# Row maxima added to the stacked queries by identity matmuls, with key scores seven steps behind

**Profile.** How to read it: one execution, slowest core, us unless ns; L and a number is a source line. 1 busy time by engine, 2 the same in 40 slices (tenths; PEclk the granted TensorE clock), 3 DMA queues, 4 the chain that set the end, 5 groups by cost and what they waited for, 6 DMA issues and landing times.

```text
span 144.4 us, 3215 instructions
## 1 busy us (share of the span) xinstructions
PE 123.2 (85%) x1133; PEld 75.8 (53%) x1134; DVE 118.1 (82%) x303; ACT 80.0 (55%) x176; POOL 44.1 (31%) x85
## 2 busy tenths in 40 slices
PE   5699888558958979996996999999999994999961
PEld 2256675333223324432452546457896984797861
DVE  6467797879999897996999497665899989998972
ACT  3035713930158868895986788983545651555600
POOL 8351002026240201202040325334445641664620
PEclk9999999999999999999999999999999999999999
DMA  4999508653770033200000000000000000010001
GB/s 124 356 343 359 140 6 158 133 88 62 141 146 13 4 66 50 41 9 0 5 0 11 0 5 5 0 0 2 2 0 0 5 0 0 0 36 2 0 5 36
DMA packets 8255, 8.49 MB, mean 59 GB/s; under 512 B 808, under 2 KB 6320, under 8 KB 8240
## 3 DMA queue, kind: packets, MB, share of 16 engines
q1 hardware_dynamic: 7952, 7.47, 21.5%
q10 hardware_dynamic: 288, 0.82, 1.8%
HBM read 4.75 MB, written 0.26 MB: 35 GB/s over the span
## 4 chain that ended last, share of the span: by engine, by line
PE 42%; DVE 29%; DMA 11%; ACT 7%; issue 6%; POOL 1%; SPq 0%; DVEq 0%; ACTq 0%; POOLq 0%
PE ps L1039 9%; DMA qst<-nmp 7%; PE ps L1054 6%; PE ps L1057 5%; DVE m L761 5%; PE ps L1012 4%; PE ps L1073 4%; PE ps L996 4%; DVE big L742 4%; DVE big L723 4%; DVE xbo L753 3%; ACT pT L465 3%; DMA xs<-x 3%; DMA qst<-qparts 2%; DVE stats L534 2%
## 5 line engine op out<-in xcount | busy, mean ns | idle before, releaser
L761 DVE TENSOR_REDUCE m<-ps 128x2 f32<-128x1024 f32 x32 | 38.0, 1219 | 3.2 <-PE ps L996 2.8
L465 ACT ACTIVATE pT<-ps 128x512 f32<-128x512 f32 x64 | 34.5, 590 | 9.5 <-PE ps L1012 9.3
L315 POOL TENSOR_TENSOR big<-big 128x256 f32<-128x256 f32 x32 | 25.1, 783 | 30.8 <-DVE big L726 30.8
L996 PE MATMUL ps<-kst,qst 64*128 64x512 bf16 x64 | 18.1, 382 | 5.2 <-DMA qst<-nmp 3.3
L1054 PE MATMUL ps<-xnT,wexp 128*128 128x256 f32 x64 | 20.2, 397 | 1.7 <-DVE big L723 1.7
L1039 PE MATMUL ps<-pT,vaug 128*32 128x256 f32 x256 | 20.4, 391 | 0.0
L498 ACT ACTIVATE big<-ps,bup 128x256 f32<-128x256 f32 x32 | 15.0, 468 | 9.3 <-PE ps L1057 8.9
L1012 PE MATMUL ps<-qst,kst 64*128 64x256 bf16 x128 | 18.9, 273 | 0.6 <-DMA qst<-nmp 0.4
L487 ACT ACTIVATE big<-big 128x256 f32<-128x256 f32 x32 | 13.3, 415 | 10.8 <-DVE big L723 10.0
L1057 PE MATMUL ps<-xnT,wexp 128*128 128x256 f32 x64 | 19.0, 379 | 0.0
L1073 PE MATMUL ps<-wexp,big 128*128 128x128 f32 x128 | 17.2, 279 | 1.4 <-DVE xbo L753 1.3
(11 more groups left out here) (130 smaller groups left out, 149.1 us busy)
## 6 DMA issues: line engine op xcount, KB each, us to landing
wexp<-gu SPq DMA_DIRECT2D x1, 2048.0 KB, 11.2
kst<-kparts SPq DMA_DIRECT2D x16, 128.0 KB, 3.2
qst<-qparts SPq DMA_DIRECT2D x16, 64.0 KB, 2.5
ctx_sb<-ctxT ACTq DMA_DIRECT2D x1, 512.0 KB, 5.0
w<-pack SPq DMA_DIRECT2D x1, 412.0 KB, 5.4
w<-pack ACTq DMA_DIRECT2D x1, 290.0 KB, 3.7
xs<-x SPq DMA_DIRECT2D x2, 128.0 KB, 4.6
out<-xbo SPq DMA_DIRECT2D x2, 128.0 KB, 1.8
```

The lines of the kernel that those rows point to most:

```text
L315: nc.gpsimd.tensor_tensor(gu3[:, n % 2, :], g1[:, n % 2, :], u3[:, n % 2, :], ALU.mult).then_inc(gu3_ready, 1)
L465: nc.scalar.activation(pT2[:, g % RING, 1 - k:4:2, :], psb(4 + k).rearrange("p (j q) -> p j q", j=2), ACT.Exp, scale=float(HD2) ** -0.5).t ...
L761: nc.vector.tensor_reduce(m2[:, qt, 2 * pair:2 * pair + 2], ps[:, s2_bank(g):s2_bank(g) + 2, :], AX.X, ALU.max, negate=True).then_inc(m2_r ...
L996: last = mm(psb(s2_bank(g) + s), qst[half, pair, b, qt * P:(qt + 1) * P], kst[half, pair, b * SK:(b + 1) * SK], start=True, stop=True)
```

**Old kernel.**

| what | before |
|---|---|
| time, median of 3 runs (lowest to highest) | 146.59 us (145.29 to 148.58) |
| the profiled execution: its own time, its span | 146.27 us, 144.4 us |
| PE busy | 123.2 us, 85% of the span |
| DVE busy | 118.1 us, 82% |
| ACT busy | 80.0 us, 55% |
| GpSimd busy | 44.1 us, 31% |
| chain of waits: PE, DVE, DMA, ACT, issue | 42%, 29%, 11%, 7%, 6% |
| of it the transfer of the maxima (DMA qst<-nmp) | 7% |
| DVE row maxima (L761), 32 times | 38.0 us, 1219 ns each |
| ACT exponentials (L465), 64 times | 34.5 us, 590 ns each |

**Reference program.**

```python
N_HEAD = 16
qp, kp, vp = q @ Wq.T, k @ Wk.T, v @ Wv.T
qh = qp.reshape(b, lq, N_HEAD, -1).transpose(0, 2, 1, 3)     # head size 8
kh = kp.reshape(b, lv, N_HEAD, -1).transpose(0, 2, 1, 3)
vh = vp.reshape(b, lv, N_HEAD, -1).transpose(0, 2, 1, 3)
scores = jnp.einsum('bhqd,bhkd->bhqk', qh, kh) / jnp.sqrt(jnp.float32(d))
p = jax.nn.softmax(scores, axis=-1)
attn = jnp.einsum('bhqk,bhkd->bhqd', p, vh)
return attn.transpose(0, 2, 1, 3).reshape(b, lq, -1) @ Wo.T
```

**Patch.** Each part of the split maxima now lies in `nmq` with a column for each of the eight slots, zero but for the slots of the maxima. PE copies the unit's stacked queries into bank 7 with an identity matmul over 512 columns, and four more identity matmuls add the transposed maxima to them; ACT copies the whole bank back into `qst`. The eight transfers of the maxima are gone, with `nmp`. Key scores lag by seven steps in place of eight; background steps move by one, and ten expert chunks in place of eleven lie in the steps. The wait for `x1_ready` moves from the first key scores to the first weighted values. The order of the remaining transfers is the keys, then the queries, of each sequence.

```diff
-LAG2 = 8
+LAG2 = 7
-        nmq = sb("nmq", [P, 2, 2, 2, HD2, 2], bf16)
-        nmp = sb("nmp", [4 * HD2, 2, S], bf16)
+        nmq = sb("nmq", [P, 2, 2, 2, 2, HD2, SLOTS], bf16)
...
-        BACKGROUND = {9: ("xn2", 1), 11: ("q2", 1), 27: ("o2T", 0), 28: ("y2", 0), 31: ("xn3", 0), 32: ("router", 0), 35: ("cwT", 0), 36: ("bias", 0)}
+        BACKGROUND = {9: ("xn2", 1), 11: ("q2", 1), 26: ("o2T", 0), 27: ("y2", 0), 30: ("xn3", 0), 31: ("router", 0), 35: ("cwT", 0), 36: ("bias", 0)}
...
-        chunk_at = {**{FFN_FROM + n: n for n in range(NC * AHEAD)}, **{40: 8, 41: 9, 43: 10}}
+        chunk_at = {**{FFN_FROM + n: n for n in range(NC * AHEAD)}, **{40: 8, 42: 9}}
...
-        LATE = {11: ("o2T", 1), 12: ("y2", 1), 15: ("xn3", 1), 19: ("router", 1), 23: ("cwT", 1), 25: ("bias", 1)}
+        LATE = {10: ("o2T", 1), 11: ("y2", 1), 14: ("xn3", 1), 18: ("router", 1), 22: ("cwT", 1), 24: ("bias", 1)}
...
-            def stack_maxima(u):
-                b, quad = unit(u)
-                sp.wait_ge(m7_read, use["maxima", u] + 1)
-                sp.dma_start(qst[TERMS:P:SLOTS, 2 * quad:2 * quad + 2, b, :], nmp[:, u % 2, :]).then_inc(d_nm[u], 16)
...
             def max_rows(u):
                 act.wait_ge(m7_full, use["maxima", u] + 1)
-                if u >= 2:
-                    act.wait_ge(d_nm[u - 2], 16)
-                nc.scalar.activation(nmp[:, u % 2, :], ps[0:4 * HD2, M7, 0:S], ACT.Copy).then_inc(m7_read, 1)
+                b, quad = unit(u)
+                nc.scalar.activation(qst[:, 2 * quad:2 * quad + 2, b, :], psb(M7).rearrange("p (g q) -> p g q", g=2), ACT.Copy).then_inc(m7_read, 1)
...
                 if kind == "maxima":
                     pe.wait_ge(nmq_ready, b + 1)
-                    last = [mm(ps[0:4 * HD2, M7, j * P:(j + 1) * P], nmq[:, b % 2, j, :, :, :].rearrange("p s j g -> p (s j g)"), identb,
-                               start=True, stop=True) for j in two][-1]
+                    bb, quad = unit(b)
+                    mm(psb(M7), identb, qst[:, 2 * quad:2 * quad + 2, bb, :], start=True, stop=False)
+                    for gg in two:
+                        for j in two:
+                            last = mm(ps[:, M7, gg * S + j * P:gg * S + (j + 1) * P], nmq[:, b % 2, j, gg, :, :, :].rearrange("p s j t -> p (s j t)"), identb,
+                                      start=False, stop=(gg == 1 and j == 1))
...
                 if keys and (g - LAG2) % 4 == 0:
-                    pe.wait_ge(d_nm[(g - LAG2) // 4], 16)
+                    pe.wait_ge(m7_read, use["maxima", (g - LAG2) // 4] + 1)
```

More of the change, by code:

```diff
@@ L170, in build @@
         d_qst = [sem(f"d_qst{k}") for k in range(B * NPAIR)]
-        d_nm = [sem(f"d_nm{u}") for u in range(UNITS)]
         d_out = sem("d_out")
@@ L264, in stack_queries @@
                     sp.dma_start(qst[:, pair, b, :], qparts[2 * pair * HD2:2 * (pair + 1) * HD2, :, b * S:(b + 1) * S]).then_inc(d_qst[b * NPAIR + pair], 16)
-            def stack_maxima(u):
-                b, quad = unit(u)
-                sp.wait_ge(m7_read, use["maxima", u] + 1)
-                sp.dma_start(qst[TERMS:P:SLOTS, 2 * quad:2 * quad + 2, b, :], nmp[:, u % 2, :]).then_inc(d_nm[u], 16)
             stack_keys(0, range(NPAIR))
             stack_queries(0, range(NPAIR))
[L274 to L284, removed]
+            stack_keys(1, range(NPAIR))
+            stack_queries(1, range(NPAIR))
             for b in range(B):
@@ L293, in split_max @@
             b, quad = unit(u)
-            m = m2[:, 2 * b:2 * b + 2, 4 * quad:4 * quad + 4].rearrange("p i (g s) -> p i s g", s=2)
+            m = m2[:, 2 * b:2 * b + 2, 4 * quad:4 * quad + 4].rearrange("p i (g s) -> p i g s", s=2)
             k = u % 2
@@ L300, in split_max @@
                 pool.wait_ge(m7_full, use["maxima", u - 2] + 1)
-            nc.gpsimd.tensor_copy(nmq[:, k, :, :, 0, :], m).then_inc(pchain, 1)
+            part = lambda t: nmq[:, k, :, :, :, t, TERMS]
+            nc.gpsimd.tensor_copy(part(0), m).then_inc(pchain, 1)
             pool.wait_ge(pchain, 3 * u + 1)
-            nc.gpsimd.tensor_tensor(nmr[:, :, :, :], m, nmq[:, k, :, :, 0, :], ALU.subtract).then_inc(pchain, 1)
+            nc.gpsimd.tensor_tensor(nmr[:, :, :, :], m, part(0), ALU.subtract).then_inc(pchain, 1)
             pool.wait_ge(pchain, 3 * u + 2)
-            nc.gpsimd.tensor_copy(nmq[:, k, :, :, 1, :], nmr[:, :, :, :]).then_inc(pchain, 1)
+            nc.gpsimd.tensor_copy(part(1), nmr[:, :, :, :]).then_inc(pchain, 1)
             pool.wait_ge(pchain, 3 * u + 3)
-            nc.gpsimd.tensor_tensor(nmq[:, k, :, :, 2, :], nmr[:, :, :, :], nmq[:, k, :, :, 1, :], ALU.subtract).then_inc(nmq_ready, 1)
+            nc.gpsimd.tensor_tensor(part(2), nmr[:, :, :, :], part(1), ALU.subtract).then_inc(nmq_ready, 1)
         def gate_times_up(pool, n):
@@ L321, in _ @@
             nc.gpsimd.memset(qparts[:, TERMS:SLOTS, :].rearrange("p a b -> p (a b)").bitcast(fp32), 0.0).then_inc(ones_ready, 1)
-            nc.gpsimd.memset(nmq[:, :, :, :, :, :].rearrange("p a b c d e -> p (a b c d e)").bitcast(fp32), 0.0).then_inc(ones_ready, 1)
+            nc.gpsimd.memset(nmq[:, :, :, :, :, :, :].rearrange("p a b c d e f -> p (a b c d e f)").bitcast(fp32), 0.0).then_inc(ones_ready, 1)
             nc.gpsimd.memset(vaug[:, NKT:, :, :], 0.0).then_inc(vaug_clear, 1)
@@ L1008, in key_heads @@
                 else:
-                    pe.wait_ge(x1_ready, B)
                     pe.wait_ge(k32_ready, 1)
@@ L1032, in weighted_values @@
                 step = g % 4
+                if g == 0:
+                    pe.wait_ge(x1_ready, B)
                 if step == 0 and g >= 4:
```

**Effect.** Slower: a run takes 4.8% more time than it did.

The kernel after took 155.65 us (median of 10 runs, 152.26 to 157.26), the kernel before 146.53 us (median of 10 runs beside them): slower. The ratio is 1.0475, with a 95% interval of 1.0373 to 1.0577. This ratio leaves the most disturbed runs out, and for the kernel after it rests on its runs at the highest granted TensorE clock, so it is smaller than the ratio of the medians, 1.062. The profiled execution took 157.06 us, with a span of 155.3 us and a mean clock of 0.945; that of before had 1.00.

A forecast was written before the change was run, and what follows sets the result against it. DVE was taken to pace these steps. Plus 2.3 us over five units and 0.9 at the last maxima, less 1.2 for the shorter lag, gave plus 2, taken as 1.2: 147.8 us, 80% range 143.3 to 151.3.

The forecast's parts named there:

- the transfer's removal would bring little: Steps between about 42 and 79 us: waits of 5.1 us (transfer) and 2.5 us (ACT's copy) go, little reaches the end.
- the maxima wait behind DVE's read of the outputs: Bank 7 with lag 7: PE waits 0.5 us before the next unit's maxima, DVE idles some 1.1 us, units take 6.5.
- five units at plus 0.45 us: Units of the split maxima: each about 6.5 us, 0.45 more, which over five units makes plus 2.3 us.
- DVE's background work would fill some of the bubbles: DVE's idle gaps in the units: background work fills some, so the sum of plus 2 us was taken as 1.2.
- 3.15 us forecast before the deductions: Added waits for the maxima: plus 2.3 us over five units and about 0.9 at the last maxima, behind the router's work.
- the shorter lag gives back a step, 1.2 us: Key scores at lag seven: about one step fewer, 1.2 us given back.
- The strongest way to the slower side: DVE a whole reduction (1.24 us) behind at its read in most units: about 151 us; slower by over 2% had 0.34.

**Why the prediction was wrong.**

The main cause of the measured outcome is the order of the users of PSUM bank 7. With the lag of seven the transposes of the heads' outputs stand directly ahead of the next unit's maxima on PE; the maxima wait for DVE's read of the outputs, and DVE then waits for the row heads behind the maxima. With nothing but the output transposes (and the background steps behind them) put one step later, the changed kernel took 147.96 us in place of 155.65 us. A fall of PE's granted clock is the second, smaller cause. Sixteen filler matmuls, whose results nobody reads, in PE's idle time took 2.0 us off the median of the changed kernel (153.62 us, four runs only), and 2.7 us off the one with the order put back (145.31 us).

Point by point:

- The forecast was 147.8 us, between 143.3 and 151.3 us, with no clear change as the likeliest outcome. Measured were 155.65 us against 146.53 us.
- That the transfer's removal would bring little because DVE paces these steps: borne out in the total. With the lag of eight and the old places of the steps the identity matmuls took 146.20 us against 146.77 us for the kernel before, timed beside it. The reason does not hold: before the change PE was the busier of the two between 54 and 78 us, with 22.11 us against DVE's 20.75 us.

```profile
54.00:78.00 24.00, 22.11 (x246) 9.93 (x246) 20.75 (x31) 19.43 (x41) 3.86 (x17) 1.00 0.10 18
```

  With the order put back and the fillers in, a unit takes 5.70 us with PE busy throughout and DVE busy for 5.05 us, against some 6.05 us before, so PE then paces it.
- That the maxima wait behind DVE's read of the outputs: this was the right mechanism, and in plain units (those without background work) nearly the right size of the waits. Forecast were 0.5 us of waiting on PE, 1.1 us of idle time on DVE and units of 6.5 us; the trace has 0.56, 1.25 and 6.70 us.
- The step that failed is the one that turned this into a sum: five units at plus 0.45 us, and less than that because DVE's background work would fill some of the bubbles. In two of the three stretches with background work it does the opposite: DVE's read of the outputs is still later. Ahead of the seventh unit's maxima the changed kernel has, with the norm (L530) and a reduction (L745) between the transposes and the read:

```profile
82.90 0.44 PE L939 MATMUL ps<-w,oq 128*128 128x128 f32 x2
82.95 0.59 DVE L530 TENSOR_SCALAR xn<-x,mv,rstd 128x128 f32<-128x128 f32 x2
83.46 1.22 DVE L745 TENSOR_REDUCE m<-ps 128x2 f32<-128x1024 f32 x1
84.59 0.20 DVE L697 RECIPROCAL rs<-ps 128x8 f32<-128x8 f32 x1
84.82 0.23 DVE L698 TENSOR_TENSOR xs<-ps,rs 128x64 f32<-128x64 f32 x1
```

  The read ends 1.71 us after the transposes, where it ends 0.49 us after them in a plain unit. What this costs is seen with the fillers in, where the clock is 1.00 from 30 to 78 us, as the distance from the start of one unit's maxima to the next. The last two columns differ in nothing but the order and the background steps that move with it:

| unit to unit | before, us | after with fillers, us | the same with the order put back, us |
|---|---|---|---|
| second to third (query parts on DVE) | 6.27 | 8.37 | 6.86 |
| third to fourth | 6.34 | 6.69 | 5.71 |
| fourth to fifth | 5.24 | 6.70 | 5.70 |
| fifth to sixth | 6.89 | 6.70 | 5.70 |
| sixth to seventh (residual and norm on DVE) | 5.91 | 8.55 | 6.40 |
| seventh to eighth (router on DVE) | 8.97 | 9.76 | 8.26 |

  Against the kernel before, the first and the fifth row come to 2.10 and 2.64 us where 0.45 each was forecast, and all six rows to 7.15 us against 3.15 us forecast before the deductions. The three plain units come to 0.54 us more each (20.09 less 18.47, over three). That this is close to the 0.45 forecast is partly luck: the rest of the change had made them shorter (17.11 us for the three with the order put back), a gain that the forecast left out. The order by itself, read from the last two columns, costs about 1.0 us in each plain unit, 1.51 and 2.15 us in the first and the fifth row and 1.50 us in the last, 8.14 us in all. The fifth and the last row also hold a fall of the clock (0.86 between 78 and 90 us) that follows 1.77 us of PE's idle time ahead of the maxima and is gone with the order put back.
- That the shorter lag gives back a step, 1.2 us: not seen in that size. From the start of the last maxima to the end of the span the kernel before needs 60.9 us and the changed one 60.4 us, 0.5 us less. At a clock of 1.00 lag seven with the order put back and the idle time filled took 144.86 to 145.16 us, lag eight with the identity matmuls 145.08 to 145.31 us.
- The granted clock was in no term of the sum. The shorter lag takes away a step with five filler matmuls: in this part PE runs fillers from step 2 to the step before the first key scores, five of them in step 7, and that step now is the first with key scores. In the changed kernel PE was idle for 1.48 us ahead of 43.74 us, and then matmuls of 512 columns went from 0.38 to 0.60 us, with a clock of 0.67 between 46 and 54 us. With the idle time filled, the clock was 1.00 there. That the five fillers alone decide this is not shown: with the lag of eight and these five back, one trace still has 0.88 and 0.91 between 38 and 54 us. A still earlier fall, from about 31 us, lies ahead of the changed steps. PE is as thinly busy there before (1.06 us of the 2 us from 30 us) as after (1.26 us); the kernel before also has single runs down to 0.965, but 6 of its 25 at 1.00, and the changed kernel none of 12. What of the change makes this early fall more frequent was not isolated. The Trainium skill (TensorE: Matmul & The Clock Gate, "Part 1: The HAM clock gate") states that a monitor gates the clock by how busy PE has been, between two levels of 1.2 and 2.4 GHz. The trace agrees: of the stretches of 2 us between 32 and 54 us those from 32 to 36 and from 46 to 50 us are at 0.50, which is 1.2 GHz, those from 38 to 44 and from 52 to 54 us at 1.00, and the others hold a change; ahead of the second fall PE was busy for 0.52 us of the 2 us from 42 us.
- The strongest way to the slower side was given as DVE being a whole reduction behind in most units, 151 us. DVE was no further behind than forecast in the plain units; the measured time went past this by the plain units' full price, the units with background work and the clock.

**What to carry to other kernels.**

When one buffer is shared in turn by several kinds of work, a shift of the pipeline by one step changes who stands behind whom: list the users of the buffer in the new order, and for each the engine that must read it before the next may write. A reader with a deep queue (here DVE, behind 1.22 us reductions and all its background work) should not be the one that the next user on the leading engine waits for: here putting that user ahead again took 155.65 us to 147.96 us. Price such a wait in the stages where the reader has most to do, not in a plain one.

**What the runs showed of the hardware that was not expected.**

How far one kernel's time follows the granted clock from run to run: the changed kernel took 152.26 us at a mean clock of 0.989 and 157.06 us at 0.945, and the kernel before 145.39 to 145.95 us at 1.00 and 148.52 to 149.13 us at 0.965. Sixteen filler matmuls in idle time of PE (six near 28 to 31 us, ten in two steps behind) went with medians 2.0 and 2.7 us lower, with and without the changed order. In both traces with them the clock was 1.00 from 30 to 54 us, where it was 0.57 to 0.91 and 0.76 to 0.81 without. The ten lay on the chain that ended last (1.19 us for each five), and the kernels were faster even so.
